# Scales of two small units sent by DMA from SyncE, and word loads tied to VectorE's progress

### Which function is being tuned?

```python
def fake_quant(x, scale, zp):
    return (jnp.clip(jnp.round(x / scale + zp), 0.0, 255.0) - zp) * scale

def dequant_q40(w, s, out_features, in_features):   # w: int32, one byte each; GROUP = 64
    msb = w >> 4
    lsb = (w & 15 ^ 8) - 8
    g = jnp.concatenate([msb, lsb], axis=1).reshape(-1, GROUP)
    return (g.astype(s.dtype) * s[:, None]).reshape(out_features, in_features)

# x: (2, 512, 1024); ctx: (2, 1024, 1024); hidden: 2752
x = x + fake_quant(layernorm(x), x1_scale, x1_zp) @ fake_quant(ctx, x2_scale, x2_zp)
y = layernorm(x)
W1, W3 = dequant_q40(w1, s1, 2752, 1024), dequant_q40(w3, s3, 2752, 1024)
W2 = dequant_q40(w2, s2, 1024, 2752)
out = x + (silu(y @ W1.T) * (y @ W3.T)) @ W2.T
```

### Which lines change?

- The scales of units 2 and 3 come by DMA out of `s_early`: 16 transfers issued by SyncE, behind the word loads of units 0 to 3 and before that of unit 4, each once `s_early` is complete. The 8 picking products (two groups of 4) and the 4 copies of ScalarE that did this go; GpSimd makes 8 picking matrices, not 12.
- VectorE reads the scales of these two units in two parts of 192 per row.
- The load of unit u waits until VectorE has weighed both pieces of unit u-4, not until ScalarE has shifted unit u-4.

```diff
--- before.py
+++ after.py
@@ -67,10 +67,12 @@
 EARLY = 4
 QUARTER = ROW // 4
 EARLY_LANES = [(0, 2, 4, 6), (1, 3, 5, 7), (8, 10), (9, 11)]
+
+EARLY_PART = [QUARTER, QUARTER, CHUNKS[0], CHUNKS[0]]
 S_TILES = 2
 EARLY_S, LATE_S = range(S_TILES)
 MATRICES = 3
-PICKS = 12
+PICKS = 8
 
 ROUND_OF = [(b, k) for b in range(len(BLOCKS)) for k in range(KINDS)]
 HT_AT = [sum(BLOCKS[b][3] for b, _ in ROUND_OF[:r]) for r in range(len(ROUND_OF))]
@@ -96,13 +98,15 @@
 FINE = 4
 
 
-SPREADS = [(0, 0, 6, 2), (0, 1, 2, 2), (1, 0, 6, 2), (1, 1, 4, 2), (2, 0, 6, 1), (3, 0, 7, 1), (2, 1, 4, 1), (3, 1, 5, 1)]
+SPREADS = [(0, 0, 6, 2), (0, 1, 2, 2), (1, 0, 6, 2), (1, 1, 4, 2)]
 SPREAD_NO = {(v, piece): e for e, (v, piece, _, _) in enumerate(SPREADS)}
 SPREAD_UNITS = sorted({v for v, *_ in SPREADS})
-SENT_UNITS = [v for v in range(NU) if v not in SPREAD_UNITS]
+
+SMALL_UNITS = [v for v in range(EARLY) if v not in SPREAD_UNITS]
+SENT_UNITS = list(range(EARLY, NU))
 
 AHEAD = 2
-AFTER_PART = {(0, 3): [3], (0, 5): [4, 5], (1, 1): [6, 7]}
+AFTER_PART = {(0, 3): [3]}
 
 MASK_AT = P
 IDENT_COLS = MASK_AT + MATRICES * S_TILES * NIBS
@@ -222,6 +226,7 @@
         raw_in = [sem(f"raw_in{t}") for t in range(RAW_SLOTS)]
         raw_first = sem("raw_first")
         nib_first = sem("nib_first")
+        small_in = [sem(f"small_in{i}") for i in range(len(SMALL_UNITS))]
         sent_in = [sem(f"sent_in{t}") for t in range(S_SLOTS)]
         ones_ok = sem("ones_ok")
         picks_ok = sem("picks_ok")
@@ -301,6 +306,12 @@
                 at = GROUP * (4 * ch - 2)
                 yield h_rows[:, piece, :, at:at + BANK // 2], src.rearrange("p (t n) -> p t n", t=2)
 
+        def small_slot(u):
+
+            parts = len(EARLY_LANES[u])
+            return s_bc[:, u % S_SLOTS, :, :].rearrange("p i n -> p (i n)")[:, 0:parts * PIECES * QUARTER] \
+                .rearrange("p (q i n) -> p q i n", q=parts, i=PIECES)
+
 
         summed = ps[:, 0:2, :].rearrange("p b n -> p (b n)")
 
@@ -321,7 +332,7 @@
             def load(u):
                 if u >= RAW_SLOTS:
 
-                    sp.wait_ge(nib_ok, u - RAW_SLOTS + 1)
+                    sp.wait_ge(weighed, weighed_to(u - RAW_SLOTS, 1))
                 words = packed[P * UNIT_AT[u]:P * (UNIT_AT[u] + flat(u))].rearrange("(p n) -> p n", p=P)
                 at = 0
                 if u == 0:
@@ -329,12 +340,25 @@
                     sp.dma_start(raw[:, 0, 0:at], words[:, 0:at]).then_inc(raw_first, 16)
                 sp.dma_start(raw[:, u % RAW_SLOTS, at:flat(u)], words[:, at:flat(u)]).then_inc(raw_in[u % RAW_SLOTS], 16)
 
+            def send_small(v):
+                for at, i in enumerate(EARLY_LANES[v]):
+                    rows = s_early[lane_rows(i), :, :].rearrange("k i n -> k (i n)").rearrange("k (o n) -> k o n", o=1)
+                    for q in range(QUARTERS):
+                        part = slice(P // QUARTERS * q, P // QUARTERS * (q + 1))
+                        sp.dma_start(small_slot(v)[part, at, :, :].rearrange("p i n -> p (i n)"),
+                                     rows.to_broadcast([LANES, STEP, PIECES * QUARTER])).then_inc(
+                            small_in[SMALL_UNITS.index(v)], 16)
+
             sp.dma_start(x2[:, :], x).then_inc(x_in, 16)
             sp.dma_start(late[:, 0:TABLE_COLS], tables).then_inc(tables_in, 16)
             ctx_rows = ctx_in.rearrange("(k p) n -> p k n", p=P)
             for i, (t, c0, c1) in enumerate(CTX_PARTS):
                 sp.dma_start(ctx_land[:, t, c0:c1], ctx_rows[:, t, c0:c1]).then_inc(ctx_in_s[i], 16)
             for u in range(NU):
+                if u == RAW_SLOTS:
+                    sp.wait_ge(s_lo_ok[EARLY_S], NIBS)
+                    for v in SMALL_UNITS:
+                        send_small(v)
                 load(u)
                 if u == RAW_SLOTS:
                     sp.dma_start(ident16[:, :], ident16_in).then_inc(ident16_in_s, 16)
@@ -455,9 +479,6 @@
                 v, piece, b0, banks = SPREADS[e]
                 n = NIBS * UNITS[v][1]
                 act.wait_ge(spread_ok, e + 1)
-                if v >= S_SLOTS:
-
-                    act.wait_ge(weighed, weighed_to(v - S_SLOTS, piece))
                 dst = s_bc[:, v % S_SLOTS, piece, 0:n]
                 src = ps[:, b0:b0 + banks, :].rearrange("p b n -> p (b n)")[:, 0:n]
                 nc.scalar.copy(dst if piece else dst.bitcast(BF16), src).then_inc(held_ok, 1)
@@ -536,9 +557,6 @@
             for u in range(NU):
                 if u + NIB_SLOTS < NU:
                     shift(u + NIB_SLOTS)
-                if u == 0:
-                    for e in range(4, 8):
-                        hold_scales(e)
                 for r in TURNS.get(u - 1, []):
                     hold_turned(turned)
                     turned += 1
@@ -675,13 +693,26 @@
 
                     if u in SPREAD_UNITS:
                         dve.wait_ge(held_ok, SPREAD_NO[u, piece] + 1)
+                    elif u in SMALL_UNITS:
+                        dve.wait_ge(small_in[SMALL_UNITS.index(u)], 16 * QUARTERS * len(EARLY_LANES[u]))
                     else:
                         dve.wait_ge(sent_in[u % S_SLOTS], sent_to(u))
-                src = nibs[:, u % NIB_SLOTS, n * k0:n * k1].bitcast(I16).rearrange("p (k n) -> p k n", k=k1 - k0)
-                dst = wdq[:, u % W_SLOTS, piece, n * k0:n * k1, :].rearrange("p (k n) j -> p k (n j)", k=k1 - k0)
-                by = s_bc[:, u % S_SLOTS, piece, 0:NIBS * n]
-                by = (by if piece else by.bitcast(BF16)).rearrange("p (k n) -> p k n", k=1)
-                nc.vector.tensor_tensor(dst, src, by.to_broadcast([P, k1 - k0, NIBS * n]), ALU.mult).then_inc(weighed, 1)
+                src = nibs[:, u % NIB_SLOTS, n * k0:n * k1].bitcast(I16)
+                dst = wdq[:, u % W_SLOTS, piece, n * k0:n * k1, :].rearrange("p n j -> p (n j)")
+                if u in SMALL_UNITS:
+                    parts, w = len(EARLY_LANES[u]), EARLY_PART[u]
+                    by = small_slot(u)[:, :, piece, 0:w]
+                    by = (by if piece else by.bitcast(BF16)).rearrange("p (k q) w -> p k q w", k=1)
+                    src = src.rearrange("p (k q w) -> p k q w", q=parts, w=w)
+                    dst = dst.rearrange("p (k q w) -> p k q w", q=parts, w=w)
+                    by = by.to_broadcast([P, k1 - k0, parts, w])
+                else:
+                    by = s_bc[:, u % S_SLOTS, piece, 0:NIBS * n]
+                    by = (by if piece else by.bitcast(BF16)).rearrange("p (k n) -> p k n", k=1)
+                    src = src.rearrange("p (k n) -> p k n", k=k1 - k0)
+                    dst = dst.rearrange("p (k n) -> p k n", k=k1 - k0)
+                    by = by.to_broadcast([P, k1 - k0, NIBS * n])
+                nc.vector.tensor_tensor(dst, src, by, ALU.mult).then_inc(weighed, 1)
 
             def weigh_piece(u, piece):
                 chi = UNITS[u][0]
@@ -841,8 +872,7 @@
             def spread(e):
 
                 v, piece, b0, _ = SPREADS[e]
-                t = EARLY_S if v < EARLY else LATE_S
-                pe.wait_ge(s_lo_ok[t] if piece else s_hi_ok[t], NIBS)
+                pe.wait_ge(s_lo_ok[EARLY_S] if piece else s_hi_ok[EARLY_S], NIBS)
                 if e == 0:
                     pe.wait_ge(picks_ok, PICKS)
                 if b0 == 2:
@@ -850,14 +880,10 @@
                 if spread_after(e):
 
                     pe.wait_ge(held_ok, spread_after(e))
-                n = NIBS * UNITS[v][1]
-                if v < EARLY:
-                    cells = [(i, QUARTER * q, 0, min(QUARTER, n - QUARTER * q)) for q, i in enumerate(EARLY_LANES[v])]
-                else:
-                    cells = [(v - EARLY, at, at, BANK) for at in range(0, n, BANK)]
-                for i, to, at, w in cells:
-                    src = s_parts[t][:, piece, at:at + w]
-                    ins = nc.tensor.matmul(ps[:, b0 + to // BANK, to % BANK:to % BANK + w], picks[:, i, :],
+                for q, i in enumerate(EARLY_LANES[v]):
+                    to = QUARTER * q
+                    src = s_early[:, piece, :]
+                    ins = nc.tensor.matmul(ps[:, b0 + to // BANK, to % BANK:to % BANK + QUARTER], picks[:, i, :],
                                            src if piece else src.bitcast(BF16), start=True, stop=True)
                 ins.then_inc(spread_ok, 1)
 
@@ -1040,8 +1066,8 @@
             late[lane_rows(u - EARLY), 0:NIBS * n] = of_lane
         else:
             for q, i in enumerate(EARLY_LANES[u]):
-                part = of_lane[:, QUARTER * q:QUARTER * q + QUARTER]
-                early[lane_rows(i), 0:part.shape[1]] = part
+                w = EARLY_PART[u]
+                early[lane_rows(i), 0:w] = of_lane[:, w * q:w * q + w]
 
     for m, s in enumerate((s1, s3)):
         by = s.reshape(HID, KC, NIBS).transpose(1, 2, 0)[..., hidden_order()]
```

### What did one profiled run look like?

The page is one execution under the profiler, slowest core; times in us unless marked ns, Lnnn a source line. Parts: engine busy times, 40 slices in busy tenths (PEclk is TensorE's granted clock), DMA queues, the critical chain, the costliest instruction groups (busy, mean ns, idle before and its releaser), DMA issues.

```text
span 127.4 us, 1933 instructions; the slowest of 8 cores (125.1 to 127.4 us)
## 1 busy us (share of the span) xinstructions
PE 115.9 (91%) x718; PEld 61.0 (48%) x718; DVE 102.6 (81%) x120; ACT 71.4 (56%) x80; POOL 34.3 (27%) x81
## 2 busy tenths in 40 slices
PE   3596999887999999999998969999999999999990
PEld 2585764572454954444443334545445454544430
DVE  0579996899999999999378599999999999934202
ACT  4299998859979674743612509657645544402200
POOL 1355200698999991110100101101000000000000
PEclk9999999999999999999999999999999999999999
DMA  4998999999999999999999999999999991000022
GB/s 143 230 294 320 331 273 268 365 361 362 349 286 291 374 387 402 384 395 394 377 389 425 287 163 147 202 250 272 222 171 205 201 180 45 0 0 5 0 82 82
DMA packets 9929, 31.57 MB, mean 248 GB/s; under 512 B 3392, under 2 KB 3648, under 8 KB 8256
## 3 DMA queue, kind: packets, MB, share of 16 engines
q1 hardware_dynamic: 5184, 23.05, 55.9%
q0 software_dynamic: 4736, 8.40, 27.5%
HBM read 22.52 MB, written 0.52 MB: 181 GB/s over the span
## 4 chain that ended last, share of the span: by engine, by line
PE 39%; DMA 34%; POOL 15%; DVE 4%; SPq 3%; issue 1%; ACT 1%; DVEq 0%; POOLq 0%
PE ps L904 36%; DMA s_bc<-s_late 22%; DMA wdq<-in_ctx 12%; POOL s_bc L368 10%; PE ps L930 3%; SPq L336 3%; DVE wdq L684 2%; ACT wdq L425 1%; POOL ln L405 1%; POOL ln L406 1%; POOL ln L409 1%; POOL ln L408 1%; DVE s_late L615 1%; POOL ln L401 1%; DVE late L710 0%
## 5 line engine op out<-in xcount | busy, mean ns | idle before, releaser
L684 DVE TENSOR_TENSOR wdq<-nibs,s_bc 128x4096 f16<-128x4096 int16 (+3 forms) x48 | 74.1, 1594 | 8.1 <-DMA s_bc<-s_late 4.9
L904 PE MATMUL ps<-wdq,xT 128*128 128x512 f16 (+1 forms) x288 | 59.6, 363 | 1.3 <-DVE wdq L684 0.7
L443 ACT ACTIVATE nibs<-raw 128x2048 int32<-128x2048 int32 (+3 forms) x20 | 30.9, 1552 | 26.5 <-DVE wdq L684 22.1
L904 PEld LDWEIGHTS ps<-wdq,xT 128*128 128x128 f16 x288 | 26.6, 96 | 31.3 <-DVE wdq L684 1.2
L904 PE MATMUL ps<-wdq,hT 128*128 128x512 f16 x132 | 30.7, 386 | 0.0
L904 PEld LDWEIGHTS ps<-wdq,hT 128*128 128x128 f16 x132 | 12.4, 96 | 15.8
L368 POOL DMA_DIRECT2D s_bc<-s_late x32 | 17.3, 613 | 8.8 <-DVE s_late L615 8.8
L485 ACT COPY hT<-ps 128x1024 f16<-128x1024 f16 (+2 forms) x12 | 8.5, 743 | 10.6 <-PE ps L930 10.6
L364 POOL DMA_DIRECT2D s_bc<-s_late x8 | 4.8, 604 | 35.2 <-DVE wdq L684 35.2
L817 PE MATMUL ps<-ones 128*128 128x128 f16 x130 | 10.1, 245 | 2.6 <-DMA x<-in_x 2.6
L817 PEld LDWEIGHTS ps<-ones 128*128 128x128 f16 x130 | 9.4, 113 | 3.4 <-DMA x<-in_x 2.8
(11 more groups left out here) (89 smaller groups left out, 62.8 us busy)
## 6 DMA issues: line engine op xcount, KB each, us to landing
raw<-in_packed SPq DMA_DIRECT2D x13, 1024.0 KB, 11.2
s_bc<-s_late POOLq DMA_DIRECT2D x32, 128.0 KB, 18.0
s_bc<-s_late POOLq DMA_DIRECT2D x8, 512.0 KB, 30.8
wdq<-in_ctx SPq DMA_DIRECT2D x7, 512.0 KB, 11.9
raw<-in_packed SPq DMA_DIRECT2D x4, 512.0 KB, 15.7
raw<-in_packed SPq DMA_DIRECT2D x2, 384.0 KB, 21.2
late<-in_tables SPq DMA_DIRECT2D x1, 710.0 KB, 6.8
x<-in_x SPq DMA_DIRECT2D x1, 514.0 KB, 3.8
```

What stands on the lines that cost most here:

```text
L443: nc.scalar.activation(nibs[:, u % NIB_SLOTS, at:flat(u)], raw[:, u % RAW_SLOTS, at:flat(u)], ACT.Copy, scale=float(2 ** LOW_SHIFT)).then_ ...
L684: nc.vector.tensor_tensor(dst, src, by.to_broadcast([P, k1 - k0, NIBS * n]), ALU.mult).then_inc(weighed, 1)
L904: ins = nc.tensor.matmul(ps[:, acc_bank(u), 0:n], turned[:, row, tile + kk, :], w, start=begin, stop=end)
```

### What were the times without the change?

| | us |
|---|---|
| median of 3 runs (130.0 to 132.13) | 130.96 |
| the profiled execution | 129.14 |
| span of its slowest core, core 3 (cores 125.1 to 127.4) | 127.4 |
| TensorE products busy in it | 115.9 |
| VectorE busy | 102.6 |
| ScalarE busy | 71.4 |
| GpSimd busy | 34.3 |

### Faster or slower?

The kernel now needs 7.3% more time.

The changed kernel takes 139.70 us (median of 4 runs, 138.53 to 140.42) against 130.48 us of the kernel before in the same comparison (129.17 to 132.13): ratio 1.073, 95% interval 1.060 to 1.087. It is slower by some 9 us, outside the range I gave. The medians in this document are over all runs of a kernel, while the ratios and their intervals leave out runs in which the chip was in a slower state, so a ratio can differ a little from the quotient of two medians. The profiled execution took 140.42 us, the span of its slowest core, core 2, is 138.6 us (before 127.4).

A forecast was written before the change was run, and what follows sets the result against it. TensorE was taken to bound the kernel from 31 us on. 130.96 us less 0.66 for pick products and 0.8 for earlier scales gave about 129.5 us, 8 times in 10 between 128.0 and 131.2 us.

The forecast's parts named there:

- TensorE sets the end: From 31 us on TensorE bounds the kernel almost without a gap, with 0.33 and 1.30 us idle put down to VectorE.
- the price of unit 4's later load: Unit 4's load starts at 33.6 instead of about 30 us; first piece weighed at 44.2, just before TensorE wants it.
- The two groups of picking products: Eight pick products leave TensorE; each group of four puts the next product 0.33 us later, so both give 0.66 us.
- The 0.8 us that I counted for this: Holding word loads back lands scales earlier, taking up to 1.6 us of TensorE's gaps; counted as 0.8 us.
- The sixteen small transfers: Queued behind the first four word loads, they should land by about 30 us, before unit 2 is weighed at about 38.
- later units have more room: Word loads after unit 4 were said to have more room than unit 4, which just holds; no cost was counted.
- My sum for unit 4: Shortest landing 6.4 us: in at 40.0, shifted at 41.9, first piece weighed at 44.2; TensorE wants it at 44.9 us.
- The other way I named: Unit 4's load takes 12.1 us, ready at 49.9 not 44.9; TensorE stands 5 us, 134.5 us; over 2% slower: 0.07.

### Why was the prediction wrong?

**What was right.** TensorE sets the end, and the price of unit 4's later load was worked out well: I had its load going out at 33.6 us, landed at 40.0 and its first piece weighed at 44.2 us, in time for TensorE at 44.9. It went out at 33.38, the shift began at 39.81, the piece was weighed at 41.81 + 2.29 = 44.10 us, and TensorE began unit 4 at 44.82 us without a gap. The two groups of picking products did leave TensorE's path, and VectorE's waits for scales (4.9 us before) are gone, as the scales land sooner (9.9 and 22.8 us in the median, not 18.0 and 30.8). The 0.8 us that I counted for this can't be read off, because other gaps stand in the place of the old ones. The sixteen small transfers, which I had landing by about 30 us, were not all issued before 30.2 us; VectorE did not wait for them.

**The step that failed: "later units have more room".** I checked the first late load only, that of unit 4, by the shortest landing of 6.4 us, and put the later ones at nothing without working them out. They had less room. They went out later: units 5, 6 and 7 at 37.92, 39.80 and 41.67 us (32.64, 35.45 and 36.18 us in the kernel before), unit 9 at 56.23 us (42.83). And they needed longer than 6.4 us to land: 7.6, 10.7 and 11.8 us, and unit 9 13.9 us, where the same loads had taken 7.4, 8.4, 11.2 and 12.1 us. So for these units most of the lateness is the later issue, and it grows: ScalarE, standing for words, kept VectorE 3.43 us from the second piece of unit 5, and the load of unit 9 waits for just that piece. Further on the landings grew as well: units 12 to 14 took 15.6, 14.4 and 15.6 us, where they had taken 11.2, 9.6 and 7.9 us. Over the whole kernel the median of the 1 MB loads rose from 11.2 to 13.4 us and ScalarE's waits for words from 4.4 to 44.1 us. Held back, the loads come in bursts or find the engines full of scales: between 54 and 58 us scales had 100.4% of the DMA engines' time and words 2.5%, where in the kernel before the words had 81.1%. With the eight broadcasts of the down units' scales left out (these units are then weighed with old scales) the median fell to 6.9 us, the waits for words to 17.3 us, and the kernel took 132.75 us.

**The deadline was the wrong one.** My sum for unit 4 compared words with the moment at which TensorE wants the weights of the same unit. But ScalarE works in order, and in its round u the shift of unit u+3 stands ahead of the silu that frees the PSUM bank (TensorE's accumulator) for unit u+2, and of the rounding of hidden values. The words of unit 6 so held up unit 5, whose first piece was weighed at 49.9 us: TensorE stood 2.42 us, until silu at 52.36 us. With the shift put last in each round, the changed kernel took 130.65 us, though ScalarE still waited 39.2 us for words. The same order gives the kernel before only 0.7% (128.89 against 129.75 us).

**The clock came on top.** Behind the 2.42 us gap the granted clock was 0.50 (1.2 GHz) between 55 and 56 us, and behind the 3.47 us gap it was 0.50 from 105.9 to 111 us, where 24 products took 7.43 us, not 5.57. Behind the 2.09 us gap it stayed at 1.00. I had left the clock out; on the slowest core it is 4.3 of the 11.2 us by which the span grew. The gaps are 7.2 us of it. With the shift put last, TensorE of no core stood longer than 1.4 us at a time from 40 us on, and the granted clock of all cores was 0.996 to 1.0.

**The other way I named** was that the load of unit 4 takes the median 12.1 us to land, so that TensorE stands 5 us for it: 134.5 us, with a chance of 0.07 for slower by over 2%. Late words were the right kind of trouble, but the unit, the path and the size were wrong, and the chance was far too small. Unit 4 itself landed after 6.4 us, the shortest landing of the trace before.

**The main cause**, then, is the new rule of the word loads, which wait until VectorE has weighed unit u-4: put alone into the kernel before, it made it 140.17 us (ratio 1.079), as slow as the whole change (139.70 us, 1.073). It reaches TensorE through ScalarE's in-order stream. One unit more of lead for every load behind that of unit 4, with the rest of the change kept, gave 129.22 us (0.993, 0.990 to 0.996): the loss sits in the last unit of lead, because with four units the load, landing, shift and weighing have to fit into too short a time.

**The other half isn't free, and I had counted it as a gain** of 0.66 us, for the picking products that go. With the old load rule and the scales of the small units by DMA the kernel took 133.33 us, ratio 1.022 (1.014 to 1.030). On the slowest core VectorE waited 6.6 us for scales there, and TensorE 2.5 us for VectorE. Under the new rule the same part makes no difference that shows (139.70 with it, 140.17 us without). Why it costs under the old rule is not shown. What is: 0.5 MB more in rows of 1 KB pass in SyncE's queue when the broadcasts begin, and the load of unit 4 lands after 9.9 instead of 6.4 us. Which property of them does it, their packets, their 13.7 us of issuing or the weighing in parts, was not tried.

### What carries over to other kernels?

A prefetch distance has to cover the later issue and the slowest landing that the new rule itself will bring, for every load and not only the first; hold a queue back and the other queue's backlog can take its place. Ask also whether a late datum delays what releases the next load, as here, where lateness grew from load to load. For each late datum find every instruction that stands behind its wait on the same in-order engine, and take the earliest deadline among them. Where a wait may be long, try it last in the round: here that order kept nearly all of 39 us of waits on ScalarE away from TensorE.

### What did the runs show of the hardware?

- A queue that has run empty can be long in getting its turn back. In the kernel after, the load issued at 56.23 us had moved no data by 58 us, while the scale queue moved 277 packets. In the kernel before, the load of unit 15, issued at 71.67 us with no other word load pending, landed after 17.1 us; from 71.6 to 80.5 us the word queue moved no packet and the scale queue 743. Where no scales were in the way (the down units' broadcasts left out, units 13 to 17) a load's first data packet came 0.94 to 1.04 us after its issue. What decides how long the wait is was not tried.
- The eight broadcasts in 512 KB pieces took more of the DMA engines than the 32 in 128 KB pieces that carry as much. With all of them the scale queue moved 8.40 MB in 23.3% of 138.6 us, 32.3 us; without the eight, 4.20 MB in 10.0% of 130.6 us, 13.1 us. So the eight took, by this estimate from two runs, about 19.2 us for 4.20 MB, 4.6 us for each MB, against 3.1. Within the kernel before the same shows: 1.78 MB in 19.5% of the 24 us from 42 to 66 us, when the small pieces pass, are 2.6 us for each MB; the 1.44 MB from 71.6 to 80.5 us are 6.6 us for each MB. Whether the size of the pieces is the reason, or what else passes at the time, was not tried.
- SyncE needed 13.7 us to issue the sixteen transfers of 32 KB, 0.68 to 1.87 us each with a median of 0.685 us. A load of 1 MB took it 0.33 us to issue from unit 4 on, but the word loads ahead of the sixteen had taken 0.56 to 2.03 us each.
